# Order of one step in a graph-network kernel: z of the pair before placed between y and p, fp32 products grouped, VectorE and ScalarE reordered

**Profiler page.** One profiled execution on the slowest core, in us unless ns is written; L12 is line 12 of the kernel. 1 busy time (PEld: TensorE's weight loads), 2 busy tenths in 40 slices (PEclk: granted clock), 3 DMA queues, 4 the chain that ended last, 5 costly groups with the idle time before them and its releaser, 6 DMA issues.

```text
span 423.7 us, 9393 instructions
## 1 busy us (share of the span) xinstructions
PE 411.3 (97%) x3015; PEld 382.0 (90%) x3015; DVE 383.0 (90%) x1230; ACT 286.1 (68%) x684; POOL 227.8 (54%) x332
## 2 busy tenths in 40 slices
PE   9879999999999999999999999999999999999992
PEld 7779999999999999999999899999999999999991
DVE  3898899999999999999998999999999999999885
ACT  2755667766676776667677666776766677676572
POOL 1335565446556544655655566565456656544571
PEclk9999999999999999999999999999999999999997
DMA  7431325443233433433444433324443336412002
GB/s 222 125 64 29 59 42 88 87 88 79 53 83 50 88 89 89 76 56 79 55 88 89 87 63 74 68 62 88 88 89 73 63 71 60 64 39 39 26 26 74
DMA packets 44924, 31.05 MB, mean 73 GB/s; under 512 B 6975, under 2 KB 44621, under 8 KB 44877
## 3 DMA queue, kind: packets, MB, share of 16 engines
q1 hardware_dynamic: 43372, 28.89, 34.6%
q10 hardware_dynamic: 1504, 1.57, 1.2%
HBM read 22.03 MB, written 8.42 MB: 72 GB/s over the span
## 4 chain that ended last, share of the span: by engine, by line
PE 92%; DMA 3%; DVE 2%; issue 1%; POOL 0%; ACT 0%; SPq 0%; POOLq 0%; DVEq 0%
PE bank L1045 46%; PE bank L1138 22%; PE bank L1055 7%; PE bank L1119 6%; PE bank L1020 3%; PE bank L1076 3%; PE bank L1152 2%; PE bank L1038 2%; DMA hub_sb<-in_adj_dram 2%; DMA w_raw<-in_L_gnn_W_dram 1%; PE bank L1036 1%; PE bank L963 1%; DVE w2g L627 0%; DVE w1t_low L620 0%; DVE x L756 0%
## 5 line engine op out<-in xcount | busy, mean ns | idle before, releaser
L400 POOL TENSOR_TENSOR rstd<-veps,minus_half 128x2 f32<-128x2 f32 x64 | 45.5, 711 | 110.7 <-DVE veps L706 110.7
L484 ACT ACTIVATE h<-bank,vec_cols 128x256 f32<-128x256 f32 x128 | 53.6, 469 | 47.6 <-PE bank L1045 47.6
L303 POOL TENSOR_TENSOR h_sq<-h_sq 128x256 f32<-128x256 f32 x62 | 45.0, 746 | 48.5 <-ACT h_sq L492 48.5
L1138 PE MATMUL bank<-w2c_high,h_high 128*128 128x258 f32 x256 | 68.4, 293 | 0.0
L1138 PE MATMUL bank<-w2c_low,h_high 128*128 128x258 f32 x256 | 65.6, 283 | 0.0
L711 DVE TENSOR_TENSOR h_low<-h,h_high 128x512 fp32r<-128x512 f32 x64 | 44.5, 696 | 13.9 <-ACT h_high L488 12.1
L1045 PE MATMUL bank<-u_t_high,w1t_high 128*128 128x256 f32 x256 | 50.7, 280 | 0.0
L1045 PE MATMUL bank<-u_t_high,w1t_low 128*128 128x256 f32 x256 | 50.6, 279 | 0.0
L1045 PE MATMUL bank<-u_t_low,w1t_high 128*128 128x256 f32 x256 | 50.5, 279 | 0.0
L513 ACT ACTIVATE yb_high<-bank 128x256 fp32r<-128x256 f32 x64 | 24.6, 385 | 37.3 <-PE bank L1045 33.0
L1138 PEld LDWEIGHTS bank<-w2c_high,h_high 128*128 128x128 f32 x256 | 48.5, 189 | 0.5 <-issue 0.2
(11 more groups left out here) (118 smaller groups left out, 1117.8 us busy)
## 6 DMA issues: line engine op xcount, KB each, us to landing
x_sb<-in_x_dram SPq DMA_DIRECT2D x31, 256.0 KB, 5.4
out_dram<-out_sb SPq DMA_DIRECT2D x31, 256.0 KB, 5.1
adj_sb<-in_adj_dram SPq DMA_DIRECT2D x30, 128.0 KB, 5.0
hub_sb<-in_adj_dram SPq DMA_DIRECT2D x30, 128.0 KB, 5.5
dn_wide<-dn_rows SPq DMA_DIRECT2D x30, 128.0 KB, 4.0
w_raw<-in_L_gnn_W_dram ACTq DMA_DIRECT2D x2, 512.0 KB, 4.7
w_raw<-in_L_gnn_W_dram SPq DMA_DIRECT2D x4, 128.0 KB, 3.6
dn_rows<-dn SPq DMA_DIRECT2D x30, 1.0 KB, 4.4
```

The source lines that it names most:

```text
L303: nc.gpsimd.tensor_tensor(h_sq2[:, b], h_sq[:, 2 * b], h_sq[:, 2 * b + 1], ALU.add).then_inc(s_h_sq2, 1)
L400: nc.gpsimd.tensor_tensor(rstd, veps[:, :], minus_half[:, :], ALU.pow).then_inc(s_rstd, 1)
L484: nc.scalar.activation(h[:, m], z_part(i, c, m), ACT.Relu, bias=b1_col[:, m:m + 1]).then_inc(s_h, 1)
L1138: last = mm(ps_q[g][:, 0:D + 2], h_split[part][:, m, g, :], w2c[other][:, m, :], start=((part, m, other) == (HIGH, 0, HIGH)), stop=((part, ...
```

**Starting point.**

- time, median of 3 runs: 423.55 us (423.49 to 423.86)
- profiled execution: its time, its span: 425.55 us, 423.7 us
- TensorE clock granted, mean: 0.994 of full speed
- PE busy: 411.3 us (97%)
- PE weight loads busy: 382.0 us (90%)
- VectorE (DVE) busy: 383.0 us (90%)
- ScalarE (ACT) busy: 286.1 us (68%)
- GpSimd (POOL) busy: 227.8 us (54%)
- chain that ended last, by engine: PE 92%, DMA 3%, DVE 2%
- period of a step in the middle of the span: 12.37 us

**Reference program.**

```python
# layer 0
agg = einsum('bij,bjf->bif', adj, x) / maximum(adj.sum(-1), 1e-6)
x1  = layernorm(x + relu(concat([x, agg], 2) @ W.T))
# layer 1: two hypergraph convolutions, H = (adj != 0), Dn and Be inverse degrees
conv(v, W, b) = Dn * (H @ (Be * (H.T @ (v @ W.T)))) + b
h   = layernorm(relu(conv(x1, W1, b1)), gamma, beta)       # 512 hidden
out = layernorm(x1 + conv(h, W2, b2) + x1)
```

**Modification.**

`z_ahead` holds for steps 2 to 30 (29 of them); the other steps keep their order. In those steps TensorE runs y, z (c-1), p, turn of adj (c+1), G, turn of x (c+1), f (c-2), q (c-1), u, turn of squares. `z_product` waits for the two halves of q one by one, each ahead of the half of z that overwrites it. VectorE runs `scale_q` ahead of both `low_yb`, marks edges and sums adj of pair c+2 early, then `low_h` of the first half, `add_y`, `gather` and `merge` of pair c, `invert_counts`, `low_h` of the second half, `scale_g`, `norm1` and the low part of x. ScalarE copies x's turn after adj's, and GpSimd picks hub rows ahead of an inverse root. No instruction is added or removed.

```diff
@@ -288,6 +288,10 @@
 
             return ps_z_last[m] if is_last(i, c) else ps_z[m // 2][:, (m % 2) * 2 * P:(m % 2 + 1) * 2 * P]
 
+        def z_ahead(i, c):
+
+            return 2 <= c < PAIRS - 1
+
         def sq_bank(i, c):
 
             return ps_sq_last if is_last(i, c) else ps_sq
@@ -427,9 +431,11 @@
                     nc.gpsimd.tensor_tensor(h_sq[:, 0:2], h[:, 0:2], h[:, 0:2], ALU.mult).then_inc(s_last_sq, 1)
                     pool.wait_ge(s_last_sq, 1)
                     nc.gpsimd.tensor_tensor(h_sq2[:, 0], h_sq[:, 0], h_sq[:, 1], ALU.add).then_inc(s_last_sq2, 1)
+                if z_ahead(i, c) and live(i, c + 2):
+                    pick(i, c + 2)
                 if live(i, c - 3):
                     inverse_root(i, c - 3, rstd2[:, (c - 3) % 2], veps2, s_veps2, s_rstd2)
-                if live(i, c + 2) and later(i, c, 1):
+                if live(i, c + 2) and later(i, c, 1) and not z_ahead(i, c):
                     pick(i, c + 2)
                 if live(i, c):
                     inverse_root(i, c, rstd1[:, :], veps1, s_veps1, s_rstd1)
@@ -570,7 +576,8 @@
                 if live(i, c):
                     copy_yb(i, c, 1)
                 if live(i, c + 1):
-                    copy_x_t(i, c + 1)
+                    if not z_ahead(i, c):
+                        copy_x_t(i, c + 1)
                     scale_adj(i, c + 1)
                 if live(i, c - 1):
                     relu_h(i, c - 1, 0)
@@ -580,6 +587,8 @@
                     square_h(1)
                 if live(i, c + 1):
                     copy_adj_t(i, c + 1)
+                    if z_ahead(i, c):
+                        copy_x_t(i, c + 1)
                     scale_edges(i, c + 1)
                 if live(i, c):
                     copy_u(i, c)
@@ -787,15 +796,19 @@
                 if is_step(i, c, 0):
                     first_step()
                     return
-                if live(i, c):
+                if live(i, c) and not z_ahead(i, c):
                     low_yb(i, c, 0)
                 if live(i, c - 2):
                     dve.wait_ge(s_rstd_h, nth(i, c - 2))
                     if later(i, c - 2, 1):
                         dve.wait_ge(s_f_ps, nth(i, c - 3, 2, 1))
                     scale_q(i, c - 2)
+                if z_ahead(i, c):
+                    low_yb(i, c, 0)
                 if live(i, c):
                     low_yb(i, c, 1)
+                if z_ahead(i, c) and live(i, c + 2):
+                    mark_edges(i, c + 2)
                 if is_last(i, c - 2):
                     gather(i, c - 3, pre2[:, (c - 3) % 2], stats2, s_pre2, s_stats2)
                     merge(i, c - 3, stats2, mv2, veps2, s_mv2, s_veps2)
@@ -803,24 +816,35 @@
                     if is_last(i, c - 3):
                         dve.wait_ge(s_shift2, nth(i, c - 4))
                     merge(i, c - 3, stats2, mv2, veps2, s_mv2, s_veps2)
-                if live(i, c + 2) and later(i, c, 2):
+                if live(i, c + 2) and later(i, c, 2) and not z_ahead(i, c):
                     mark_edges(i, c + 2)
-                if live(i, c):
-                    scale_g(i, c)
-                if live(i, c):
+                if z_ahead(i, c):
+                    if live(i, c + 2):
+                        sum_adj(i, c + 2)
+                    low_h(i, c - 1, 0)
                     add_y(i, c)
                     gather(i, c, pre1, stats1, s_pre1, s_stats1)
-                if live(i, c + 1):
+                    merge(i, c, stats1, mv1, veps1, s_mv1, s_veps1)
+                    invert_counts(i, c + 1)
+                    low_h(i, c - 1, 1)
+                    scale_g(i, c)
+                    norm1(i, c)
                     low_part(x_t, ps_x_t[:, :], s_x_hi, s_x_t, nth(i, c + 1))
-                if live(i, c):
+                elif live(i, c):
+                    scale_g(i, c)
+                    add_y(i, c)
+                    gather(i, c, pre1, stats1, s_pre1, s_stats1)
+                if not z_ahead(i, c) and live(i, c + 1):
+                    low_part(x_t, ps_x_t[:, :], s_x_hi, s_x_t, nth(i, c + 1))
+                if not z_ahead(i, c) and live(i, c):
                     merge(i, c, stats1, mv1, veps1, s_mv1, s_veps1)
-                if live(i, c - 1):
+                if not z_ahead(i, c) and live(i, c - 1):
                     low_h(i, c - 1, 0)
-                if live(i, c):
+                if not z_ahead(i, c) and live(i, c):
                     norm1(i, c)
-                if live(i, c - 1):
+                if not z_ahead(i, c) and live(i, c - 1):
                     low_h(i, c - 1, 1)
-                if live(i, c + 1):
+                if not z_ahead(i, c) and live(i, c + 1):
                     invert_counts(i, c + 1)
                 if is_last(i, c - 1):
                     dve.wait_ge(s_h_sq, nth(i, c - 2, 2, 1) + 1)
@@ -841,7 +865,7 @@
                     dve.wait_ge(s_out, nth(i, c - 4, 2, 1))
                     nc.vector.tensor_scalar(out_sb[:, (c - 3) % 2, 1], pre2[:, (c - 3) % 2, 1], mv2[:, 1, 0:1],
                                             rstd2[:, (c - 3) % 2, 1:2], ALU.subtract, ALU.mult).then_inc(s_out, 1)
-                if live(i, c + 2):
+                if live(i, c + 2) and not z_ahead(i, c):
                     sum_adj(i, c + 2)
                 if is_last(i, c):
                     low_u(i, c)
@@ -1085,6 +1109,28 @@
                     product(ps_y[g][:, 0:D], 1, lambda a, k: adj_t_split[a][:, c % 2, g, :],
                             lambda b, k: yb[b][:, g, :], added=True).then_inc(s_p_ps, 1)
 
+            def z_product(i, c):
+
+                if is_step(i, c, 1):
+                    pe.wait_ge(s_centred, KH)
+                    pe.wait_ge(s_beta_w2, 1)
+                pe.wait_ge(s_u_t, nth(i, c - 1))
+                for m in range(KH):
+                    if m % 2 == 0 and later(i, c - 1, 1) and not is_last(i, c - 1):
+                        pe.wait_ge(s_q, nth(i, c - 2, 2, m // 2))
+                    if is_last(i, c - 1) and m == KH - 1:
+                        pe.wait_ge(s_sq_sum, nth(i, c - 2))
+                    last = product(z_part(i, c - 1, m), KD,
+                                   lambda a, k: w1t[a][:, k, m * P:(m + 1) * P], lambda b, k: u_t[b][:, k])
+                    last.then_inc(s_z_ps, 1)
+
+            def f_product(i, c):
+
+                for g in range(2):
+                    pe.wait_ge(s_q, nth(i, c - 2, 2, g))
+                    pe.wait_ge(s_pre1, nth(i, c, 2, g))
+                    mm(ps_f[g], g_sb[:, (c - 2) % 4, g, :], q_sb[:, g, :], start=True, stop=True).then_inc(s_f_ps, 1)
+
             def step(i, c):
                 if is_step(i, c, 0):
                     first_step()
@@ -1092,33 +1138,25 @@
                 if live(i, c):
                     for g in range(2):
                         y_product(i, c, g)
-                if live(i, c + 1):
+                if z_ahead(i, c):
+                    z_product(i, c)
+                    neighbours(i, c)
+                    turn_adj(i, c + 1)
+                    edge_products(i, c)
                     turn_x(i, c + 1)
-                if live(i, c):
-                    edge_products(i, c)
-                    neighbours(i, c)
-                if live(i, c - 1):
-
-                    if is_step(i, c, 1):
-                        pe.wait_ge(s_centred, KH)
-                        pe.wait_ge(s_beta_w2, 1)
-                    pe.wait_ge(s_u_t, nth(i, c - 1))
-                    if later(i, c - 1, 1) and not is_last(i, c - 1):
-                        pe.wait_ge(s_q, nth(i, c - 2, 2, 1))
-                    for m in range(KH):
-                        if is_last(i, c - 1) and m == KH - 1:
-                            pe.wait_ge(s_sq_sum, nth(i, c - 2))
-                        last = product(z_part(i, c - 1, m), KD,
-                                       lambda a, k: w1t[a][:, k, m * P:(m + 1) * P], lambda b, k: u_t[b][:, k])
-                        last.then_inc(s_z_ps, 1)
-                if live(i, c - 2) and not is_drain(i, c):
-
-                    for g in range(2):
-                        pe.wait_ge(s_q, nth(i, c - 2, 2, g))
-                        pe.wait_ge(s_pre1, nth(i, c, 2, g))
-                        mm(ps_f[g], g_sb[:, (c - 2) % 4, g, :], q_sb[:, g, :], start=True, stop=True).then_inc(s_f_ps, 1)
-                if live(i, c + 1):
-                    turn_adj(i, c + 1)
+                    f_product(i, c)
+                else:
+                    if live(i, c + 1):
+                        turn_x(i, c + 1)
+                    if live(i, c):
+                        edge_products(i, c)
+                        neighbours(i, c)
+                    if live(i, c - 1):
+                        z_product(i, c)
+                    if live(i, c - 2) and not is_drain(i, c):
+                        f_product(i, c)
+                    if live(i, c + 1):
+                        turn_adj(i, c + 1)
```

**Effect.** Change in run time: +6.7%.

The kernel takes 452.16 us (452.04 to 452.51) against 423.52 us beside it: 1.0674 times as long, 95% interval 1.0657 to 1.0691, or 28.6 us more.

What follows compares the result with a forecast made beforehand. TensorE was taken to bound the kernel at 12.37 us a step, with VectorE nearly as full; 12.37 - 0.35 + 1.0 + 0.3 = 13.3, taken as 13.2, and 29 x 0.83 = 24 us more gave 447 us, range 437 to 453.

Steps and rivals of the forecast that it cites:

- a step of 13.3 us shaved to 13.2: VectorE's step: 12.37 less 0.35 idle before, plus waits of 1.0 and 0.3 us; taken as 13.2 for shorter small operations.
- The stretch from the reading of q to the first low part of h: Start of the loop: first half of q 0.5, half of z 1.4, to relu 0.25, to low part 1.53; together 3.68 us.
- About 1.0 us of idle time there: VectorE between q's reading and the first low part of h: about 2.7 us of work left in 3.68 us.
- The wait for the inverse root: VectorE at the loop's end: q starts 1.01 us behind veps_h, only low_u fills that, so it waits 0.3 us.
- The shaving to 13.2 us: Some short VectorE operations that lasted until a GpSimd operation ended may shorten, so 13.2 was taken instead of 13.3 us.
- The gain of 0.08 us a step from one passage less between fp32 and fp32r products: On TensorE at p's first matmul: 0.20 us against 0.117 for the others, saving 0.08 us, or 2.4 us over 29 steps.

**Why the prediction was right, and where it was wrong.**

The main cause of the 28.6 us: the new order closes a loop through VectorE that is longer than TensorE's own step. z of one pair may be written only once q of the pair before has been read. From that reading on, VectorE waits for half of z, the relu and the high part of h; behind the first low part of h it has 8.54 us of its own operations, some of them stretched beside GpSimd's, up to veps_h, the variance of h (6.42 before), and the inverse root then releases the next reading of q. That is 13.37 us a step where TensorE needed 12.37, and 29 changed steps make 29 us. It is shown by taking work off the loop: with the statistics of the second norm moved into the waiting stretch and GpSimd's sum of x1 and the bias, beside the loop's end, cut to two columns with four buffers, 23.9 of the 28.6 us came back (428.23 us); with the sum of adj, 0.6 us, put back behind the first low part of h the kernel took 463.63 us.

Point by point:

- **Direction and mechanism: right.** The forecast was slower, 447 us in 437 to 453, by a loop through the reading of q, z, relu, the low part of h and VectorE's work behind it, with a step of 13.3 us shaved to 13.2. A step measured 13.37 us and the kernel 452.16 us. That a sum through VectorE alone came so near is in part luck: GpSimd's lane beside the end of the loop, which the forecast did not have, is as long as VectorE's (last point).
- **The stretch from the reading of q to the first low part of h: 3.68 us expected, 3.85 us measured.** z starts 0.63 us behind the reading, and its first half took 1.66 us to the relu.
- **About 1.0 us of idle time there: right in sum, but it shows as two things.** 0.57 us is idle. The other half hides in a busy operation: veps, the norm's variance with its epsilon, two columns wide, shows 0.66 us where the same operation otherwise takes 0.17, and ends 0.03 us behind GpSimd's pick beside it; with the statistics put ahead of it, so that it came behind the pick, it showed 0.17 us. Most of the busy time of veps is here waiting time.
- **The wait for the inverse root: 0.3 us expected, 0.22 us measured.**
- **The shaving to 13.2 us was wrong.** Small operations were to shorten as they leave GpSimd's. The shift did (0.47 to 0.20 us), but the norm's scaling now runs beside GpSimd's sums of squares and shows 1.26 us for two instead of 0.73. It lies on the loop too, and it loses more than the shift gains; the unshaved 13.3 us was nearer. The lines of the kernel before, then of the kernel after:

```profile
217.28 0.73 DVE L756 TENSOR_SCALAR x<-pre,mv,rstd 128x256 f32<-128x256 f32 x2
...
220.43 0.47 DVE L836 SCALAR_TENSOR_TENSOR shift<-mv,rstd 128x2 f32<-128x2 f32 x1
```

```profile
217.44 1.49 POOL L307 TENSOR_TENSOR h_sq<-h_sq 128x256 f32<-128x256 f32 x2
...
217.81 1.26 DVE L765 TENSOR_SCALAR x<-pre,mv,rstd 128x256 f32<-128x256 f32 x2
...
221.03 0.20 DVE L860 SCALAR_TENSOR_TENSOR shift<-mv,rstd 128x2 f32<-128x2 f32 x1
```

- **The gain of 0.08 us a step from one passage less between fp32 and fp32r products was wrong: there is none to see.** The forecast read it from 0.20 us between the starts of the first two matmuls of p, where others stand 0.117 apart. But the four G matmuls ahead of it start only 0.37 us before p, and in the chain they take 0.45 us, what they also take with another fp32 group behind them. So the 0.08 us looks like a matter of where the boundary is drawn. The timeline and the chain of the kernel before:

```profile
212.38 0.61 PE L1076 MATMUL bank<-edges_t,edges_be_t 128*128 128x128 f32 x4
...
212.54 0.45 PE bank L1076 x4
212.99 3.51 PE bank L1045 x30
```

and the chain of the run with both edits (statistics moved, GpSimd's sum cut down), where TensorE is all but full; L1104 is G, L1048 the turn of x, L1136 f, and L1073 y, z and p:

```profile
206.28 0.45 PE bank L1104 x4
206.72 0.44 PE bank L1048 x4
207.16 0.87 PE bank L1136 x4
...
212.00 6.46 PE bank L1073 x42
```

G takes 0.45 us behind either order. y, z and p together take 6.46 us against 2.79 + 3.51 = 6.30 before: z still starts only 0.64 us behind the start of q's reading, as it must wait for it, and the step there is 12.54 us. 0.17 us in each of 29 steps is about the 4.7 us that are left to the time before.

- **What the forecast did not have: GpSimd as a second lane of the loop's end.** With the statistics alone moved into the waiting stretch, 0.75 us of VectorE's work a step, the kernel fell by 0.9 us in all, to 451.28. VectorE's last operations (safe, the floor under adj's sums, 0.75 for 0.18 us; dn, the inverse degrees, 0.45 for 0.16) then waited until GpSimd's sum of x1 and the bias and its low part of adj had ended, and those start from the residual, which came as late in the loop as before. With that sum alone cut to two columns and given four buffers the kernel took 441.02 us, with both edits 428.23. The Trainium skill, page "SBUF — State Buffer", section "Who interferes with whom", says that a VectorE instruction with two inputs in SBUF contends with a GpSimd instruction that reads SBUF, and that the second to issue blocks until the first has ended. The trace agrees for GpSimd's operations on 256 columns: safe and dn have two inputs in SBUF and end within 0.03 us of x_b and adj_t_low, while the sum of squares, which reads PSUM alone, takes 0.41 us beside x_b, and 0.41 us with both edits, where GpSimd stands idle. No blocking shows beside GpSimd's two-column inverse root: the second low part of h, also with two inputs in SBUF, starts 0.09 us behind it in the changed kernel and takes 0.67 us beside its 0.69 us, no longer than the first one's 0.69 us with GpSimd idle.

Two simpler readings of the profile are ruled out. TensorE's 22.2 us of waits ahead of z are not the cost by themselves: with TensorE's old order and the rest changed, z stood behind p again and the kernel took 499.89 us. Nor is VectorE's new order alone at fault: with VectorE's old order and the rest changed it took 504.15 us. Each half needs the other, and the pair is still slower than the old pair. The new orders of ScalarE and GpSimd were not put back by themselves. Whether another arrangement behind an early z would keep up was not tried; the run with both edits leaves out the second residual and is no candidate as it stands.

**What to carry to other kernels.**

Where two engines are nearly full, price a new order as a loop: start at the buffer that one engine must read before the other may overwrite it, follow the chain back to the same reading one step later, and set the in-order work of the fuller engine that lies on it against the step of before. Moving a product earlier is a loss if the other engine then has nothing to do until its result arrives, and all its work behind it. When work taken off such a loop gives nothing back, look at the last small operations for durations that stretch to the end of a neighbour's operation.

**What was not expected of the hardware.**

VectorE operations of two to four columns showed 0.45 to 0.75 us where they ended together with a GpSimd operation on 256 columns and 0.15 to 0.18 us without one, while a VectorE operation on 512 columns beside GpSimd's two-column inverse root showed no more than elsewhere (0.67 us). Scaling two tiles of 128x256 in SBUF took 1.26 us beside GpSimd's sums of squares and 0.73 us without them. The gaps between starts at a passage from fp32 to fp32r matmuls showed 0.20 us, but no time that another order saved.
